# Two neighbour sums of batch 1 by accumulating DMAs, per-chunk signals of the pooled sums, and other placing of small steps in batch 0

## The diff under test

Batch 1's neighbour sums leave GpSimd's arithmetic. SP loads x shifted one way into x_up (whole batch, 1 MB); GpSimd, once that has landed, issues a DMA that adds x shifted the other way to it, in the DMA's own adder. The same is done for the token neighbours in x_nb, whose load waits until batch 0 has finished with the tile (x1_done at 2), and DVE now writes the two edge columns itself in `stencil_last`. No engine waits for x2_summed any more before these sums, and DVE waits for a whole DMA where it waited for a half.

`pooled` does the four own-chunk products of a chunk first and the outer product last, waits for the outer weights only ahead of the first outer product, and signals each chunk; `pooled_added` waits per chunk. On DVE `own_scaling(0, 1)` moves ahead of `outer_rows_split(0)`, and the weights' low parts are placed as 1 + 3 where they were 2 + 2. On ACT `tokens_out(0, 1)` moves ahead of `outer_exps(0)`, and the first table probe waits for GpSimd's first identity in place of its eleventh step. Of the warm-up products, 11 become 7 and two groups of 8 are dropped.

```diff
-    WARM = [11, 3, 8, 8]
+    WARM = [7, 3]
...
+            def neighbours_load():
+
+                sp.dma_start(x_up[:, 1, :, :], x_rows[2:2 + D, 1, :].rearrange("(c p) s -> p c s", p=P)) \
+                  .then_inc(rows_in, 16)
+                sp.wait_ge(x1_done, NTB)
+                sp.dma_start(x_nb[:, :, 1:S - 1], x_rows[1:1 + D, 1, 0:S - 2].rearrange("(c p) s -> p c s", p=P)) \
+                  .then_inc(tokens_in, 16)
...
-            pool.wait_ge(x2_summed, NTB * DC)
-            for h in range(NTB):
-                rows_sum(1, h)
-                tokens_sum(1, h)
+            pool.wait_ge(rows_in, 16)
+            pool.dma_start(x_up[:, 1, :, :], x_rows[0:D, 1, :].rearrange("(c p) s -> p c s", p=P),
+                           accum_op=ALU.add).then_inc(rows_summed, 16)
+            pool.wait_ge(tokens_in, 16)
+            pool.dma_start(x_nb[:, :, 1:S - 1], x_rows[1:1 + D, 1, 2:S].rearrange("(c p) s -> p c s", p=P),
+                           accum_op=ALU.add).then_inc(tokens_summed, 16)
...
-            act.wait_ge(pool_step, 11)
-            nc.scalar.activation(table_probe[:, :], ones[0:A, 0:1], ACT.Tanh)
+            act.wait_ge(beside_done, 1)
+            nc.scalar.activation(table_probe[:, :], ident[0:A, 0:1], ACT.Tanh)
...
             tokens_out(0, 0)
+            tokens_out(0, 1)
             outer_exps(0)
             inner_exps(0, 0)
             inner_exps(0, 1)
-            tokens_out(0, 1)
...
-                dve.wait_ge(rows_summed, h + 1)
+                dve.wait_ge(rows_summed, 16)
...
-                    dve.wait_ge(tokens_summed, 2 * (h + 1))
+                    dve.wait_ge(tokens_summed, 16)
+                    edge, inner = ((0, 1), (S - 1, S - 2))[h]
+                    link(nc.vector.tensor_scalar(x_nb[:, :, edge:edge + 1],
+                                                 xT[:, :, b * S + inner:b * S + inner + 1], 2.0, None, ALU.mult))
...
-                dve.wait_ge(pooled_ps, tb + 1)
                 for c in range(DC):
+                    dve.wait_ge(pooled_ps, DC * tb + c + 1)
...
             own_scaling(0, 0)
+            own_scaling(0, 1)
             outer_rows_split(0)
-            own_scaling(0, 1)
             ctx_low(0)
             outer_spread(0, 0)
             outer_spread(0, 1)
-            fc_low(2, 4)
+            fc_low(2, 3)
             pooled_added(0)
             x2_low(0)
             pooled_added(1)
+            fc_low(3, 6)
             x2_low(1)
-            fc_low(4, 6)
...
-                    mm(bank, ctx_parts[:, b, c * P:(c + 1) * P],
-                       outer_t[:, b, h * TB:(h + 1) * TB], True, False)
                     for i in range(TB // P):
                         k = h * (TB // P) + i
-                        last = mm(bank[:, i * P:(i + 1) * P], x_tok[:, b, k, c * P:(c + 1) * P],
-                                  probs_t[:, b, k, :], False, i == TB // P - 1)
-                last.then_inc(pooled_ps, 1)
+                        mm(bank[:, i * P:(i + 1) * P], x_tok[:, b, k, c * P:(c + 1) * P],
+                           probs_t[:, b, k, :], i == 0, False, True)
+                    if c == 0:
+                        pe.wait_ge(outert_done, NTB * b + h + 1)
+                        pe.wait_ge(ctx_done, b + 1)
+                    mm(bank, ctx_parts[:, b, c * P:(c + 1) * P],
+                       outer_t[:, b, h * TB:(h + 1) * TB], False, True, True).then_inc(pooled_ps, 1)
```

More of the change, by code:

```diff
@@ L180, in stencil_attention_experts @@
         x_in = [[sem(f"x_in{b}_{h}") for h in range(NTB)] for b in range(B)]
-        rows_in = [[sem(f"rows_in{b}_{h}") for h in range(NTB)] for b in range(B)]
+        rows_in = sem("rows_in")
+        rows_summed = sem("rows_summed")
+        tokens_in = sem("tokens_in")
+        tokens_summed = sem("tokens_summed")
         fc1_in = sem("fc1_in")
@@ L187, in stencil_attention_experts @@
         pool_step = sem("pool_step")
-        rows_summed = sem("rows_summed")
-        tokens_summed = sem("tokens_summed")
         poly_done = sem("poly_done")
@@ L315, in _ @@
             x_load(1, 1)
-            rows_load(1, 0)
-            rows_load(1, 1)
+            neighbours_load()
             def piece_load(e, k):
@@ L390, in _ @@
             nc.gpsimd.memset(counts[2], float(S - 1)).then_inc(consts_done, 1)
[L392 to L408, removed]
             pool_steps = [14]
@@ L576, in _ @@
                     if (tb, k) == (NTB, 0):
-                        act.wait_ge(pooled_ps, NT)
+                        act.wait_ge(pooled_ps, NT * DC)
             def seed(e, i):
@@ L1100, in _, with mm @@
         def _(pe):
-            def mm(out_ap, lhsT, rhs, first, last, seeded=False):
-                return nc.tensor.matmul(out_ap, lhsT, rhs, start=first, stop=last, skip_group_check=seeded)
+            def mm(out_ap, lhsT, rhs, first, last, shared=False):
+                return nc.tensor.matmul(out_ap, lhsT, rhs, start=first, stop=last, skip_group_check=shared)
             def score_layer(b, h):
@@ L1160, in pooled @@
                 pe.wait_ge(probst_done, NTB * b + h + 1)
-                pe.wait_ge(outert_done, NTB * b + h + 1)
-                pe.wait_ge(ctx_done, b + 1)
                 for c in range(DC):
                     bank = ps[:, 4 * b + 2 * c + h, :]
-                    mm(bank, ctx_parts[:, b, c * P:(c + 1) * P],
-                       outer_t[:, b, h * TB:(h + 1) * TB], True, False)
                     for i in range(TB // P):
                         k = h * (TB // P) + i
-                        last = mm(bank[:, i * P:(i + 1) * P], x_tok[:, b, k, c * P:(c + 1) * P],
-                                  probs_t[:, b, k, :], False, i == TB // P - 1)
-                last.then_inc(pooled_ps, 1)
+                        mm(bank[:, i * P:(i + 1) * P], x_tok[:, b, k, c * P:(c + 1) * P],
[5 more added lines that the diff above has]
+                       outer_t[:, b, h * TB:(h + 1) * TB], False, True, True).then_inc(pooled_ps, 1)
             def keep_warm(n):
@@ L1205, in _ @@
             outer_sums(0)
-            keep_warm(WARM[2])
             outer_transposed(0)
@@ L1211, in _ @@
             pooled(0, 1)
-            keep_warm(WARM[3])
             between = {(0, 4): [lambda: score_layer(1, 0)],
```

## The computation

```python
# L0: second differences along tokens and along features, reflected at the edges
du = zX * (left + right - 2*y) + zY * (up + down - 2*y) + zR * y * (1 - y)
x = x + du
# L1: scores v . tanh(x W1 + b1), one mask of three kinds by the batch's type, softmax over tokens,
#     pooled[j] = sum_l p[j,l] x[l] / count[j]
x = x + pooled
# L2: gelu(x fc1 + b1), then fc2, whose last 64 outputs come from the batch's own expert
x = x + fc2(gelu(fc1(x)))
# L3: 8 gated experts and a shared one: silu(x Wg) * (x Wu), then Wd
x = x + (1 - sg) * sum_e g[e] * expert_e(x) + sg * shared(x)
```

## The kernel as it stood

| | us |
|---|---|
| median of 3 runs | 1248.53 (1246.43 to 1248.85) |
| the profiled execution, its own time | 1246.95 |
| its span, first to last instruction | 1244.8 |
| busy PE, DVE, ACT, POOL | 1225.7, 879.1, 637.3, 23.4 |
| PE busy in the first 62 us | 51.2 |
| PE busy from 232 us to the end (1012.8 us) | 1007.6 |

### Profiler output for the unedited kernel

One profiled execution on the slowest core, in us unless ns is written; L12 is line 12 of the kernel. 1 busy time (PEld: TensorE's weight loads), 2 busy tenths in 40 slices (PEclk: granted clock), 3 DMA queues, 4 the chain that ended last, 5 costly groups with the idle time before them and its releaser, 6 DMA issues.

```text
span 1244.8 us, 16156 instructions
## 1 busy us (share of the span) xinstructions
PE 1225.7 (98%) x5426; PEld 999.8 (80%) x5426; DVE 879.1 (71%) x1477; ACT 637.3 (51%) x1060; POOL 23.4 (2%) x44
## 2 busy tenths in 40 slices
PE   8799999999999999999999999999999999999998
PEld 5568778888888888888888888888888888888886
DVE  7956776787577757776777677668766875777555
ACT  4445655555455545544555455445544554555443
POOL 3300000000000000000000000000000000000000
PEclk9899999999999999999999999999999999999999
DMA  7010200010001100110111010101000110010000
GB/s 223 1 51 1 64 26 13 11 53 26 14 14 51 38 0 25 38 38 0 29 34 38 0 38 25 38 0 51 25 25 0 51 36 14 13 38 1 9 25 34
DMA packets 20543, 37.67 MB, mean 30 GB/s; under 512 B 7074, under 2 KB 9122, under 8 KB 20386
## 3 DMA queue, kind: packets, MB, share of 16 engines
q1 hardware_dynamic: 19632, 37.30, 10.0%
q10 hardware_dynamic: 882, 0.02, 0.0%
HBM read 35.21 MB, written 2.10 MB: 30 GB/s over the span
## 4 chain that ended last, share of the span: by engine, by line
PE 94%; DVE 4%; ACT 1%; issue 1%; POOL 0%; DVEq 0%; POOLq 0%; ACTq 0%
PE ps L1102 93%; DVE h_lo L993 1%; DVE fcw_lo L742 0%; DVE x_lo L867 0%; DVE w_lo L884 0%; DVE poly L697 0%; ACT stage L569 0%; ACT poly L442 0%; ACT h_hi L573 0%; DVE x_dn L799 0%; PE ps L1119 0%; PE ps L1154 0%; DVE hidden L1041 0%; DVE h_lo L1028 0%; DVE hidden L1015 0%
## 5 line engine op out<-in xcount | busy, mean ns | idle before, releaser
L1102 PE MATMUL ps<-xc_hi,w_hi 128*128 128x512 f32 x1008 | 392.6, 389 | 1.0 <-DVE ps L1022 0.8
L1102 PE MATMUL ps<-xc_lo,w_hi 128*128 128x512 f32 x1008 | 392.2, 389 | 0.0
L1102 PE MATMUL ps<-xc_hi,w_lo 128*128 128x512 f32 x1008 | 392.2, 389 | 0.0
L606 ACT ACTIVATE silu<-ps 128x512 f32<-128x512 f32 x144 | 86.1, 598 | 325.1 <-PE ps L1102 325.1
L1102 PE MATMUL ps<-h_hi,w_hi 128*128 128x512 f32 x576 | 224.4, 390 | 0.8 <-DVE h_lo L1008 0.5
L1102 PE MATMUL ps<-h_hi,w_lo 128*128 128x512 f32 x576 | 224.1, 389 | 0.0
L1102 PE MATMUL ps<-h_lo,w_hi 128*128 128x512 f32 x576 | 224.1, 389 | 0.0
L1102 PEld LDWEIGHTS ps<-xc_hi,w_hi 128*128 128x128 f32 x1008 | 189.2, 188 | 42.1 <-DVE ps L1022 1.2
L1102 PEld LDWEIGHTS ps<-xc_hi,w_lo 128*128 128x128 f32 x1008 | 189.2, 188 | 39.3
L1102 PEld LDWEIGHTS ps<-xc_lo,w_hi 128*128 128x128 f32 x1008 | 189.2, 188 | 39.2
L1008 DVE TENSOR_TENSOR h_lo<-hidden,h_hi 128x512 fp32r<-128x512 f32 x144 | 99.6, 692 | 145.0 <-ACT h_hi L620 145.0
(11 more groups left out here) (141 smaller groups left out, 1031.7 us busy)
## 6 DMA issues: line engine op xcount, KB each, us to landing
piece<-in_moe_w SPq DMA_DIRECT2D x72, 384.0 KB, 3.1
out_x<-xT SPq DMA_DIRECT2D x8, 256.0 KB, 2.4
xT<-in_x_rows SPq DMA_DIRECT2D x2, 528.0 KB, 5.2
raw<-in_fc_w SPq DMA_DIRECT2D x1, 1024.0 KB, 7.3
xT<-in_x_rows SPq DMA_DIRECT2D x2, 496.0 KB, 6.5
x_up<-in_x_rows SPq DMA_DIRECT2D x1, 520.0 KB, 7.9
x_dn<-in_x_rows SPq DMA_DIRECT2D x1, 520.0 KB, 10.1
raw<-in_fc_w SPq DMA_DIRECT2D x1, 512.0 KB, 8.6
```

Source lines behind the costliest of these rows:

```text
L606: nc.scalar.activation(silu1[:, :], ps[:, BANK_E, :], ACT.Silu).then_inc(silu1_done, 1)
L1102: return nc.tensor.matmul(out_ap, lhsT, rhs, start=first, stop=last, skip_group_check=seeded)
```

## Forecast, written ahead of the run

PE bounds the kernel, but DVE's chain sets batch 1's score start: 3.7, 6.1 and 1.4 us less 0.4 give 10.8, so 1246.95 becomes 1236.2 profiled. Forecast 1237.0 us, range 1234.0 to 1242.0.

## Timing with the edit

New time over old: 0.9923, so faster.

| | before, us | after, us |
|---|---|---|
| median | 1248.35 (4 runs, 1246.43 to 1248.85) | 1238.38 (4 runs, 1236.2 to 1238.43) |
| profiled execution | 1246.95 | 1236.2 |
| span | 1244.8 | 1234.0 |
| batch 1's first score product starts | 58.63 | 47.65 |
| PE clock falls to half before 62 us | once, for 6.8 us | never |

The ratio is 0.9923, with an interval of 0.9911 to 0.9935: 10.0 us by the medians, 10.75 by the two profiled executions. The forecast was 1237.0, in a range of 1234.0 to 1242.0. The other three executions of the changed kernel took about 1238.4; the profiled one is the fastest of the four.

The account below looks back on a forecast made before the run.

Parts of the forecast that it names:

- What bounds, and where to look: Whole kernel: PE busy 1007.55 of 1012.80 us from 232 us on; what can be won lies in the first 62.
- GpSimd's toll: On DVE beside GpSimd's neighbour adds: low part, weight splits and batch 1's square run too long, 7.7 us.
- DVE walk: DVE from block 0's low parts at 35.2: first h_lo 40.7, first down product 41.5, batch 1's scores 47.8 us.
- New waits: DVE waits for whole accumulating DMAs at 44.4 and 46.2 us; both land by 42.9, hidden by 3.3.
- the nine instructions: DVE ahead of the first h_lo: two low, two sums, three splits, two low; 0.61 us each, 5.5 together.
- Rival 2: DVE's wait for the sums: both additions take over 24.3 us, so the kernel is slower than before; 6%.
- rival 1: DVE's wait for the sums: additions 2.6 to 4.8 times slower than loading, or descriptors late; 1238 to 1247 us; 10%.
- Middle warm-ups: PE, eight warm-ups behind the context sums: they stood on the path, dropping them wins 1.9 us.
- Pooled sums and signals: DVE has block 0's sums by about 33.6 us, ahead of ACT's high parts at 34.6: worth nothing.
- Head: Kernel start: seven warm-ups, no wait for GpSimd's eleventh step; neighbour products near 5.3; 0.9 us won, bounds 0.3 and 1.4.
- Rival 3: PE's clock falls without warm-ups, in gaps of 1 to 1.5 us before 41.5; 1238 to 1240.5 us; 7%.
- The time: Whole kernel: 1246.95 less 10.8 gives 1236.2 us profiled; the three runs give 1235.6 to 1238.1; forecast 1237.0.

Follow-up runs that it names:

- either direction: Neighbour sums by accumulating DMAs alone on the kernel before: 1241.0 us, ratio 0.9939; GpSimd's arithmetic put back in the changed kernel: 1246.32 us, ratio 0.9987.
- the late sums: The changed kernel with GpSimd waiting for x2_summed ahead of the first accumulating DMA, so both are issued later; 1244.08 us.
- second sample of five: The changed kernel run again unaltered, five runs and a second profile; median 1240.35 us, ratio 0.9941 to the kernel before.

## Review

### Why the prediction was right, point by point

- *What bounds, and where to look*: right. PE's part behind the scores is as long as before within 0.2 us, and all was decided ahead of it.
- *GpSimd's toll*: right in cause and size. 7.7 forecast on the long DVE forms, 7.5 measured in either direction.
- *DVE walk*: block 0's low parts at 35.08 (35.2 forecast), the first h_lo at 40.50 (40.7), the first down at 41.32 (41.5), the scores at 47.65 (47.8). That the nine instructions could be summed one by one rests on DVE being without a gap there.
- *New waits*: right that they hide, though two errors offset each other. Each addition took longer than assumed (9.1 and 10.6 us to landing, where half the rate and 2.2 us fixed give 7.3), but the first was issued at 26.64 and not at 30.5, so both had landed by 40.8, ahead of the assumed 42.9. The slack for the second was 5.3 us. Rival 2 had no part, and rival 1's price is confirmed by the late sums.
- *Middle warm-ups*: on the path as said, mis-sized by 0.2 to 0.4 (1.9 forecast, 1.5 to 1.7 measured).
- *Pooled sums and signals*: nothing forecast, 0.2 measured.
- *Head*: the step that failed, hidden by a lucky profile. It gave 0.9 and measured 1.1 in the first profile, but for the wrong reasons; the poly by the near sums, its sign, came at 10.03 and not at 9.7. Leaving out GpSimd's eleventh step bought nothing: ACT's polynomial started at 6.10 in place of 6.17, since it then waited for DVE's neg_zr, which took 1.58 us beside GpSimd's memsets, for 0.19 before:

```profile
4.48 1.58 DVE L661 TENSOR_SCALAR neg_zr<-sc_in 128x2 f32<-128x2 f32 x1
```

```profile
6.10 1.24 ACT L426 ACTIVATE poly<-xT,c,neg_zr 128x1024 f32<-128x1024 f32 x1 [2.33 <-DVE neg_zr L661]
```

And that the products start "near 5.3" took the landing of one profiled load as fixed. In all eight further profiles of kernels with seven warm-ups it landed later and PE waited 1.06 to 1.43 us for it, and in five of the eight the full clock came only between 9.7 and 11.2.

- *Rival 3, the clock*: given 7%, it happened in eight of the later profiles, between 22.1 and 24.9 us, and in none of the first ones of before and after. The forecast argued from idle gaps; the fall came with PE busy, in a row of one-column products or up to 0.8 us behind it. Near 24 us it cost 1.0 to 1.3 us where it lasted 3.4 (from the transposes to DVE's first low part, 14.9 to 15.0 in place of 13.7 to 13.9) and about 2 where it lasted 6.8; near 77 us, 3.4 us of it cost 1.2 to 2.0. That is about the 1.9 said. The Trainium skill, TensorE: Matmul & The Clock Gate, section on oscillation, ties the fall to idle gaps between groups of products; these traces agree for the gap of 5.70 of before, and show falls with PE busy as well, whose cause stays open.
- *The time*: the sum gave 1236.2 for a profiled execution, and the profiled one took 1236.2; that was its best case, with a mean granted clock of 1.000 where the other three had 0.996 to 0.999. For the median 1237.0 was forecast and 1238.38 measured, 1240.35 in the second sample of five. Half of the first miss is the choice of the figure: the median before, 1248.53, less the same 10.8 is 1237.7. The second profile shows where the rest can go. It is 5.5 us longer than the first: 2.9 up to the transposes (head), 0.95 from there to the scores (the fall at 24.4), and 1.65 behind them (a fall at 79.0).

### What to carry to other kernels

Adding two tiles on GpSimd costs the work that stands on DVE beside it, here 7.5 us for 11 us of GpSimd: read DVE's durations of one form inside and outside of GpSimd's stretch, and give the sum to a DMA where its data come from memory anyway, issued early enough (here up to 12.6 us for 1 MB). A saving of a microsecond in front of the first load's landing should be judged on several profiles, since one execution shows one landing and one phase of the clock. Where DVE waits for ACT, look at what stands ahead on ACT that nobody needs yet.

### What the runs showed of the hardware

- An accumulating DMA of 1 MB into SBUF took 9.1 and 10.6 us from issue to landing, a copy by the same queue 6.5 and 7.3; the DMA engines moved 208 GB/s when adding and 412 when loading weights, fully busy in both, and 335 when copying, 94% busy.
- TensorE's granted clock fell to its lower level (1.2 of 2.4 GHz) with PE busy, in rows of one-column products or up to 1.3 us behind them, for 3.4 or 6.8 us at a time; that these rows are the cause is not shown.
- A DVE instruction on 2 columns took 1.58 us beside GpSimd's memsets in place of 0.19, and ended when they did (6.06 and 6.04 us): small instructions pay the toll too.
